# The last attention's projections replaced by one matrix made from weights and context ahead of the tokens

**Trace summary.** One profiled execution on the slowest core, in us unless ns is written; L12 is line 12 of the kernel. 1 busy time (PEld: TensorE's weight loads), 2 busy tenths in 40 slices (PEclk: granted clock), 3 DMA queues, 4 the chain that ended last, 5 costly groups with the idle time before them and its releaser, 6 DMA issues. The chain is left out here.

```text
span 2445.3 us, 34900 instructions
## 1 busy us (share of the span) xinstructions
PE 2150.6 (88%) x12070; PEld 1809.8 (74%) x12070; DVE 1559.2 (64%) x3147; ACT 1132.8 (46%) x3299; POOL 326.5 (13%) x421
## 2 busy tenths in 40 slices
PE   4999999999999999998899999999997798087733
PEld 4888888888778887886798888888886576076521
DVE  5666666666743456676466466465566788984399
ACT  4665565556522235652445354454443337453333
POOL 1222222222300000000011011011010110010000
PEclk9999999999999998998999999999999799598976
DMA  4100110100031100001101000010000300002000
GB/s 156 44 18 27 44 44 21 42 27 18 26 92 50 52 1 1 0 27 44 44 18 35 27 27 26 27 35 18 18 1 15 115 14 1 0 1 104 3 1 35
DMA packets 25574, 79.33 MB, mean 32 GB/s; under 512 B 3408, under 2 KB 9296, under 8 KB 20048
## 3 DMA queue, kind: packets, MB, share of 16 engines
q1 hardware_dynamic: 25424, 77.31, 9.1%
HBM read 75.20 MB, written 2.10 MB: 32 GB/s over the span
## 5 line engine op out<-in xcount | busy, mean ns | idle before, releaser
L57 PE MATMUL banks<-m_nT_hi,o_wide_hi 128*128 128x256 f32 (+1 forms) x800 | 264.0, 330 | 6.3 <-DVE o_wide_lo L2076 4.7
L58 PE MATMUL banks<-m_nT_lo,o_wide_hi 128*128 128x256 f32 (+1 forms) x800 | 257.5, 322 | 0.0
L59 PE MATMUL banks<-m_nT_hi,o_wide_lo 128*128 128x256 f32 (+1 forms) x800 | 257.3, 322 | 0.0
L57 PEld LDWEIGHTS banks<-m_nT_hi,o_wide_hi 128*128 128x128 f32 x800 | 151.0, 189 | 22.4 <-DVE o_wide_lo L2076 4.9
L58 PEld LDWEIGHTS banks<-m_nT_lo,o_wide_hi 128*128 128x128 f32 x800 | 151.3, 189 | 15.1
L59 PEld LDWEIGHTS banks<-m_nT_hi,o_wide_lo 128*128 128x128 f32 x800 | 151.0, 189 | 13.2
L1969 ACT ACTIVATE o_wide_hi<-banks 128x1024 fp32r<-128x1024 f32 x64 | 65.8, 1028 | 142.3 <-PE banks L1840 142.3
L636 ACT ACTIVATE a_probs<-a_probs,a_neg_max 128x128 f32<-128x128 f32 x256 | 99.8, 391 | 55.0 <-DVE a_neg_max L755 55.0
L2061 DVE TENSOR_TENSOR o_wide_lo<-banks,o_wide_hi 128x1024 fp32r<-128x1024 f32 x64 | 78.3, 1224 | 68.9 <-ACT o_wide_hi L1969 68.9
L1941 ACT ACTIVATE a_probs<-banks,a_neg_max 128x256 f32<-128x256 f32 x256 | 117.7, 478 | 9.7 <-DVE a_neg_max L2029 9.7
L57 PE MATMUL banks<-a_w_o_hi,a_oT_hi 128*128 128x512 f32 x288 | 115.2, 400 | 4.4 <-DVE a_oT_lo L1463 2.5
(11 more groups left out here) (455 smaller groups left out, 6411.0 us busy)
## 6 DMA issues: line engine op xcount, KB each, us to landing
o_raw<-in_L_xattn_Wq SPq DMA_DIRECT2D x16, 1024.0 KB, 4.9
o_raw_o<-in_L_xattn_Wo SPq DMA_DIRECT2D x16, 1024.0 KB, 4.9
o_raw<-in_L_ffn_Wgu SPq DMA_DIRECT2D x7, 1024.0 KB, 5.0
o_raw_kv<-in_L_xattn_Wkv SPq DMA_DIRECT2D x12, 512.0 KB, 5.6
f_weights<-in_L_ffn_gate_up SPq DMA_DIRECT2D x22, 256.0 KB, 6.0
f_raw_d<-in_L_ffn_Wd SPq DMA_DIRECT2D x7, 512.0 KB, 3.5
f_weights<-in_L_ffn_down SPq DMA_DIRECT2D x11, 256.0 KB, 3.2
m_x<-in_x SPq DMA_DIRECT2D x1, 2048.0 KB, 8.3
```

The source lines that it names most:

```text
L57: pe.matmul(out, sh, mh, start=first, stop=False)
L58: pe.matmul(out, sh, ml, start=False, stop=False)
L59: return pe.matmul(out, sl, mh, start=False, stop=last)
```

**Old kernel.**

| | before |
|---|---|
| median of 3 runs | 2449.97 us |
| profiled execution, its own time | 2447.04 us |
| its span | 2445.3 us |
| TensorE matmuls busy | 2150.6 us, 88% of the span |
| VectorE busy | 1559.2 us, 64% |
| ScalarE busy | 1132.8 us, 46% |
| mean granted TensorE clock | 0.944 of full |
| TensorE busy from 2080 to 2140 us | 1.90 of 60 us |
| TensorE busy from 2240 to 2280 us | 40.00 of 40 us |

**Computes.**

```python
# sixth: feed-forward with quantisation; act_qdq needs the minimum and maximum over the whole tensor
xq = act_qdq(layernorm(x))
up = act_qdq(xq @ wu.T)
gate = act_qdq(xq @ wg.T)
sig = fixed_qdq(sigmoid(gate), 1 / 65536)
gate = act_qdq(gate * sig)
o = act_qdq(gate * up)
x = x + o @ wd.T
# seventh: attention, one head, 128 keys of the sample's own context ("features")
n = layernorm(x)
Q = n @ Wq.T + bq
K = features @ Wk.T + bk
attn = softmax(Q @ K.T / sqrt(512))
x = x + attn @ features
```

**Modification.** The scores are rewritten: Q K^T = (n Wq^T + bq)(f Wk^T + bk)^T. With M = Wk^T Wq made once and the context f multiplied by it (`side`), n only has to be turned and multiplied by the side. The term with bq and Wk gives one number for each key (`key_bias`), added to the scores by a product of one row; the term of the tokens with bk goes into the side's bias. All these products are plain f32. They are issued while the quantised output is made; the last two units of the second half's side lie in the down projection. The weights' buffer of the sixth block is kept and holds the combined matrix, the side, the context and the features. The seventh block's tokens are normalised and turned inside the feed-forward's block, without a barrier, and the separate stage for them is gone.

```diff
@@ new: context_side(nc, M, A, S) @@
+    MADE = M.bank[2:6]
+    LATE_MADE = M.bank[6:8]
+    TURNED_W = [M.bank[i] for i in (0, 1, 2, 3, 7, 4, 5, 0)]
+    SMALL = M.bank[7]
+    def turn_weights(pe, t):
+        i, c = t // KC, t % KC
+        if t == 2 * KC - 1:
+            pe.wait_ge(L3.w_copied, 1)
+        for k in range(KC):
+            last = pe.transpose(TURNED_W[t][:, tile_of(k)], L3.w[i][:, k, tile_of(c)], M.ident[:])
+        last.then_inc(L3.w_turned, 1)
+    def combine(pe, c):
+        wq, wk = L3.w_by_d
+        if c == 0:
+            pe.wait_ge(L3.w_copied, 2 * KC)
+        for k in range(KC):
+            last = pe.matmul(MADE[c], wk[:, k, tile_of(c)], wq[:, k, :], start=k == 0, stop=k == KC - 1)
+        last.then_inc(L3.m_made, 1)
+    def bias_terms(pe):
...
+        for c in range(KC):
+            for k in range(KC):
+                pe.matmul(SMALL[:, c:c + 1], wq[:, k, tile_of(c)], L3.bias[:, 1, k:k + 1], start=k == 0, stop=k == KC - 1)
+        for c in range(KC):
+            for k in range(KC):
+                pe.matmul(SMALL[:, KC + c:KC + c + 1], wk[:, k, tile_of(c)], L3.bias[:, 0, k:k + 1],
+                          start=k == 0, stop=k == KC - 1)
+        for k in range(KC):
+            last = pe.matmul(SMALL[:, OF_BOTH], L3.ones[:], L3.bias_product[:, k:k + 1], start=k == 0, stop=k == KC - 1)
+        last.then_inc(L3.small_made, 1)
+    def side(pe, half, c):
...
+        for k in range(KC):
+            last = pe.matmul(made(half, c), L3.combined[:, k, tile_of(c)], L3.cT[half][:, k, :],
+                             start=k == 0, stop=k == KC - 1)
+        last.then_inc(L3.side_made, 1)
+    def copy_side(act, n):
...
+        act.activation(L3.side[half][:, c, :], made(half, c), ACT.Identity, scale=SCALE,
+                       bias=L3.side_bias[:, c:c + 1]).then_inc(L3.side_copied, 1)
+    def key_biases(pe, half):
...
+        for b in range(4 * half, 4 * half + 4):
+            for k in range(KC):
+                last = pe.matmul(SMALL[:, 16 + b:17 + b], L3.cT[half][:, k, tile_of(b % 4)], L3.key_weights[:, k:k + 1],
+                                 start=k == 0, stop=k == KC - 1)
+        last.then_inc(L3.key_made, 1)
@@ ffn2_stage, TensorE, after the last unit of up @@
-                for n in (U, SG, O):
-                    cross_out(n)
-                    cross_back(n)
+                pe.wait_ge(L3.w_loaded, 32)
+                for t in range(2 * KC - 1):
+                    if t == 2:
+                        pe.wait_ge(s.peaked, 2 * (UNITS - 1))
+                    if t == KC + 1:
+                        pe.wait_ge(s.peaked, 2 * UNITS)
+                    L3.turn_weights(pe, t)
+                cross_out(U)
+                cross_back(U)
+                L3.turn_weights(pe, 2 * KC - 1)
+                cross_out(SG)
+                cross_back(SG)
+                for c in range(KC):
+                    L3.combine(pe, c)
+                L3.bias_terms(pe)
+                for half in range(2):
+                    L3.key_biases(pe, half)
+                    for c in range(KC if half == 0 else KC - L3.LATE):
+                        L3.context_side(pe, half, c)
+                cross_out(O)
+                cross_back(O)
@@ ffn2_stage, ScalarE, there @@
                 sigmoid(C2 - 1)
+                for t in range(KC):
+                    L3.copy_weights(act, t)
+                act.wait_ge(s.s_made, C2)
+                for t in range(KC, KC + 2):
+                    L3.copy_weights(act, t)
                 for c in range(2):
                     shift_up(c)
+                for t in range(KC + 2, 2 * KC):
+                    L3.copy_weights(act, t)
                 for c in range(C2):
                     shift_s(c)
                     if c + 2 < C2:
                         shift_up(c + 2)
+                    if 2 <= c < KC + 2:
+                        L3.copy_combined(act, c - 2)
+                    if c == KC + 2:
+                        L3.copy_bias_terms(act)
+                    if c >= KC + 4:
+                        L3.copy_context_side(act, c - KC - 4)
+                for n in range(C2 - KC - 4, 2 * KC - L3.LATE):
+                    L3.copy_context_side(act, n)
+                L3.copy_key_biases(act)
@@ ffn2_stage, the down projection @@
-        block = S.block()
+        block = S.joint_block()
+            seam_factors(pool, M, n6, 0, 4)
+            seam_factors(pool, M, n6, 4, NB)
                 if j + 1 < C2:
                     turn(j + 1)
+                if j < L3.LATE:
+                    L3.context_side(pe, 1, KC - L3.LATE + j)
                 product(j, 0)
...
-                tile_stats(dve, M, b, s.y_added, b + 1)
+                seam_stats(dve, M, n6, b, s.y_added, b + 1)
@@ attn3_stage: norm_stage("n6"), the split weights and the 16 projections are gone; what is new @@
+            def score(b):
+                pe.wait_ge(n.hi, n.base + b + 1)
...
+                G = L3.side[b // 4]
+                for k in range(KC):
+                    pe.matmul(SCORES[b % 2][:, 0:P], nT[:, b, tile_of(k)], G[:, k, tile_of(b % 4)], start=k == 0, stop=False)
+                pe.matmul(SCORES[b % 2][:, 0:P], L3.ones[0:1, :], key_row[:, tile_of(b)], start=False, stop=True
+                          ).then_inc(s.scored, 1)
+            turn_x(0)
+            turn_x(1)
+            pe.wait_ge(M.ffn2_added, NB)
+            for b in range(NB):
+                last = pe.transpose(KEY_ROW[:, b // 4, tile_of(b % 4)], L3.key_bias[:, b:b + 1], M.ident[:])
+            last.then_inc(s.keys_turned, 1)
             score(0)
-            score(1)
-            turn_p(0)
             for b in range(NB):
                 if b + 2 < NB:
-                    score(b + 2)
+                    turn_x(b + 2)
                 if b + 1 < NB:
-                    turn_p(b + 1)
...
+                    score(b + 1)
+                turn_p(b)
+                weigh(b)
@@ attn3_stage, ScalarE @@
+            copy_x(0)
+            copy_x(1)
+            act.wait_ge(s.keys_turned, 1)
+            act.activation(key_row[:], KEY_ROW.rearrange("p j n -> p (j n)"), ACT.Copy).then_inc(s.row_made, 1)
             exps(0)
+            for b in range(NB):
+                if b + 2 < NB:
+                    copy_x(b + 2)
+                if b + 1 < NB:
+                    exps(b + 1)
+                copy_p(b)
@@ attn3_stage, VectorE @@
+            for b in range(4):
+                seam_normalise(dve, M, n, b, xn[b])
+            for b in range(4, NB):
+                M.add_ffn2(b)
+            row_max(0)
+            for b in range(NB):
+                if b + 4 < NB:
+                    seam_normalise(dve, M, n, b + 4, xn[b + 4])
+                if b + 1 < NB:
+                    row_max(b + 1)
+                invert(b)
+                add_y(b)
```

More of the change, by code:

```diff
@@ L291, in _, with seam_semaphores @@
                     act.activation(M.cT[0][:, c, :], raw_ctx[:, c, :], ACT.Copy).then_inc(s.ctx_hi, 1)
-def seam_semaphores(nc, M):
+def seam_semaphores(nc, M, prefix):
     n = Named()
     names = "stats aggregated pow_step factor_ready normed turned hi split"
-    sems = [nc.alloc_semaphore(name=f"seam_{name}") for name in names.split()]
+    sems = [nc.alloc_semaphore(name=f"{prefix}_{name}") for name in names.split()]
     n.stats, n.aggregated, n.pow_step, n.factor_ready, n.normed, n.turned, n.hi, n.split = sems
@@ L415, in prefetch @@
             sp.dma_start(ln_w[:], A["L0_ffn_ln_w"]).then_inc(s.scale_loaded, 16)
-        n = seam_semaphores(nc, M)
+        n = seam_semaphores(nc, M, "n1")
         M.n1 = n
@@ L2084, in _, with context_side, use, copy_weights @@
             run(dve, turn)
+def context_side(nc, M, A, S):
+    L3 = Named()
+    SCALE = 1.0 / float(np.sqrt(D))
+    first, second, third = (slice(9 + KC * i, 9 + KC * (i + 1)) for i in range(3))
+    L3.w_slots = slice(9, 9 + 2 * KC)
+    L3.w = (M.weights[:, first, :], M.weights[:, second, :])
+    L3.combined = M.weights[:, first, :]
+    L3.side = (M.weights[:, third, :], M.weights[:, second, :])
+    L3.LATE = 2
+    L3.features = [M.weights[:, slot, :] for slot in (9, 10, 11, 12, 22, 23, 0, 1)]
+    L3.early_xn = [M.weights[:, slot, :] for slot in (2, 3, 4, 5)]
+    L3.bias = S.sb("bias", [P, 2, KC])
+    L3.bias_product = S.sb("bias_product", [P, KC])
+    L3.ones = S.sb("ones", [P, P])
+    L3.side_bias = S.sb("side_bias", [P, KC])
+    L3.key_weights = S.sb("key_weights", [P, KC])
+    L3.both_biases = S.sb("both_biases", [P, 1])
+    L3.key_bias = S.sb("key_bias", [P, NB])
+    names = ("w_turned w_copied bias_loaded w_loaded ctx_loaded ctx_late_loaded ones_made product_made m_made m_copied small_made "
+             "small_copied key_made side_made side_copied key_copied f_loaded")
+    (L3.w_turned, L3.w_copied, L3.bias_loaded, L3.w_loaded, ctx_loaded, ctx_late_loaded, L3.ones_made, L3.product_made, L3.m_made, L3.m_copied,
```

(197 more changed lines are left out.)

**Predicted.** It took VectorE to be the limit while the quantised output is made, then the serial last attention. The attention's 42 us less, minus 9 (5 and 4 of delay), is 33 less: 2417 us, range 2402 to 2434.

**Outcome.** Run time went down by 0.66%.

The changed kernel takes 2431.87 us (median of 5 runs, 2429.51 to 2437.82), against 2449.53 us for the kernel before (median of 5 runs). The ratio is 0.9934, with a 95% interval of 0.9919 to 0.9949. It is 17.7 us faster, about half of the 33 us that were forecast. The profiled span is 2429.9 us, 15.4 us less than before; the execution profiled before the change was, at 2447.04 us, a little shorter than the median of its kernel.

The account below looks back on a forecast made before the run.

Parts of the forecast that it names:

- the 33 us that were forecast: Whole kernel: 42 us less from the attention, minus 9 us of added delay, is 33 us less.
- 36 us for the 512-column products: TensorE's wait for the output's extremes: forty of the 48 added plain-f32 products of 512 columns take 36 us.
- 13 us for the one-column products: Same wait of TensorE: the 68 one-column products take about 13 us.
- a window of 52 us: The 52 us or so in which TensorE waits for the output's extremes; the added products just about fill it.
- 5 us of delay: Last exchange of extremes: 5 us later because the added products just about fill TensorE's wait.
- the forecast's 49: TensorE's wait for the output's extremes: 49 us of added products, which would become 98 at half clock.
- the forecast's 0.45 us each: Added 512-column products: two passes each, by estimate 0.45 us a pass in a stream; 603 ns was seen with overlap.
- the way to the other side: Clock stays at 0.50 under the new products: exchange of extremes 49 us later than counted, 2466 us; slower given 0.04.
- The forecast had them fit: While the quantised output is made: ScalarE's copies fit, since VectorE is the slower there; no size given.
- Four microseconds were allowed: Down projection: 4 us of delay for eight added products (7 us), as it has some slack.
- 42 us sooner: Last attention: projections leave its serial path, so it ends near 2261 instead of 2303.5, 42 us less.
- 6 and one round of 4.5: After the down projection: some 6 us for final updates, key row and first score, then eight rounds of 4.5 us, 36 us.

**Why the prediction had the direction right and the gain nearly twice too large.**

**The main cause.** The gain was 17.7 us instead of the 33 forecast because the 68 small one-column products (the bias terms and the key biases), most of them run at half clock, held TensorE past the point at which the quantised output's extremes were ready. The transposes that exchange these extremes are behind them in TensorE's program. They came at 2160.9 us instead of 2136.9, while VectorE waited for 15.3 us. With four such products in place of 68, and everything else kept, they came 24.8 us sooner, counted from the first product of the combined matrix (48.6 us after it instead of 73.4), and the kernel took 0.9835 of the time before instead of 0.9934, some 24 us less: the whole delay was gone.

**What TensorE's window costs: the step that failed.** The forecast put 36 us for the 512-column products and 13 us for the one-column products into a window of 52 us, and allowed 5 us of delay. Measured were 42.6 us, 25.9 us and, besides, 7.1 us of waits: 75.5 us, but for rounding, where the window had been 50.7 us, so the delay was 24.8 us. The step that failed is the price of the one-column products, 25.9 us instead of 13. Of the some 26.5 us above the forecast's 49 they make 12.9, the waits 7.1 and the 512-column products 6.6.

- The forecast names no row for its 13 us; the runs show that it fits the full clock alone. Each product is two passes, 136 in all. With a small product on GpSimd made earlier, so that no wait stood before them, the first 32 passes took 3.49 us, 0.109 us each, in windows with a clock of 1.00 and 0.96; at 0.50 the changed kernel's 32 took 6.83 us, 0.213 each. At the full clock all 136 would be an estimated 14.8 us, near the forecast; by that estimate the clock cost the other 11.
- The Trainium skill, "TensorE: Matmul & The Clock Gate", section "LDWEIGHTS (loading the stationary operand)", puts a load of 128 columns at an estimated 107 ns. The trace agrees at the full clock, where passes with one load each follow one another every 0.109 us (a single load is recorded with 0.19 us, so the loads overlap), and shows twice that at half clock.
- The 512-column products were sized rightly for the full clock: with the one-column products nearly gone, 16 passes took 7.11 us, where the forecast's 0.45 us each makes 7.2. The 6.6 us above the forecast go with starts at half clock: the combined matrix, the first half's side and the last two units of the window began in windows with a clock of 0.51, 0.50 and 0.50. Only for the last is it shown that the one-column products made it so: those units took 9.7 us behind them and 7.1 us without. The first half's side took 16.7 us either way; with the products nearly gone the wait for GpSimd, 4.7 us, stood close ahead of it, and the clock was 0.50 there too.
- The waits were not in the forecast. The largest, 4.6 us, is for GpSimd, whose small product of the two biases was queued behind a batch of weights. Making that product one batch earlier gave a ratio of 0.9892, about 10 us less: 4.6 of wait, and 4.5 in the bias terms (10.4 us instead of 14.9), because the clock fell later.

**The clock as the way to the other side.** The forecast named half clock as its strongest risk, but for the whole of the window, at 2466 us. It came true in part: the windows from 2112 to 2136 us show 0.50, through the one-column products and the start of the side, and the wide products after 2140 us ran at 1.00 until the next one-column products. So the delay was 24.8 us, not the 49 beyond its count that the forecast feared.

**ScalarE's copies.** The forecast had them fit, because VectorE was the slower engine there. This was not borne out as said: VectorE stood for 10.2 us because ScalarE waited in order for TensorE's results ahead of its shifts. But it cost nothing. With those copies moved behind the shifts, VectorE was ready earlier, waited 25.2 us instead of 15.3 for the exchange, and the ratio was 0.9942 against 0.9934.

**The down projection and the attention.** Four microseconds were allowed for the eight products in the down projection; from the exchange to the feed-forward's last update it takes 85.5 us instead of 81.6, 3.9 more. The attention was to end 42 us sooner against that update; it does so by 43.2. These two sums were right. Inside the second, two errors offset each other: the attention's first update comes 12.4 us after the feed-forward's last, where 6 and one round of 4.5 were counted, and the rounds are then 4.0 us apart (27.9 us for seven) instead of 4.5.

**The account.** 24.8 us lost in the window, 3.9 in the down projection, 0.8 won ahead of the window and 43.2 won in the attention give 15.3 us less, which is, but for rounding, the difference of the profiled spans (2445.3 and 2429.9). The medians differ by 17.7 us, because the execution profiled before the change was 2.5 us under its median.

**What to carry to other kernels.**

Work that is moved into an engine's idle time must be counted in the order of that engine's program, up to the instruction that others wait for: here a 0.3 us transpose stood behind the whole of it. Many tiny products cost by their number of passes, not by their arithmetic: a pass of one column took 0.109 us at the full clock and 0.213 at half, one of 512 columns only 0.44 at the full clock. What runs after them may start at half clock, so price both at the clock they will have. Before blaming a stall on one engine's order, look whether the engine behind it waits for something later anyway.

**What the runs showed of the hardware that was not expected.**

TensorE can be shown busy without a gap and still drop to half clock. With GpSimd's product made earlier, so that TensorE did not wait before the one-column products, the windows from 2100 to 2112 us have it busy for 4.00 of 4.00 us each, with the granted clock at 1.00, 0.96 and then 0.50, and all it did from 2102.3 us on were weight loads with one-column products. The changed kernel shows it again where the second half's key biases follow wide products without a gap: 1.00, 0.74, 0.50 in the windows from 2144 to 2156 us. The 512-column products raised the clock again: 0.50 in the window in which they began, then 0.90. The Trainium skill, "TensorE: Matmul & The Clock Gate", section "What's actually happening", says that the gate goes by how busy TensorE has been, and gives idleness for the half rate. The trace agrees where, with four one-column products left, TensorE stood idle for 4.7 us before them: the windows of 4 us from 2100 us on have 1.00, 0.80 and 0.50. The runs show in addition that the clock can fall while the profile has TensorE busy throughout.
